# Scan output copied between the second head's exponentials, the bound taken behind the states, four quarter units of a projection moved behind the scan

## The chip, the cores and the metric

The kernel runs on one core of a Trainium2 chip. The metric is the device time of one execution in microseconds (us); lower is better.

## The reference

The input is x of 8 images x 512 channels x 32 x 32 pixels. Four layers follow one another, each as x = x + layer(group norm of x). Cut to what matters here, the second one is a state-space block over the 1024 pixels of each image:

```python
xz = silu(einsum('oc,bchw->bohw', in_proj_w, x) + in_proj_b)     # 512 -> 1536 channels
x_ssm, res, gate = split(xz, 3)
xf = silu(conv3(x_ssm))                                           # depthwise, along the pixels
dt, B_t, C_t = from(dbc_w @ xf)                                   # per head: 1 + 8 + 8 rows; dt by softplus
# two heads of 256 channels, each over its own permutation of the pixels:
h = exp(dt * A) * h + dt * B_t * x_t                              # 8 states per channel
y_t = sum(h * C_t) + D * x_t
y = unpermuted(y) * silu(gate) + res
out = silu(out_proj_w @ y + out_proj_b)
```

The first layer is a 1x1 projection joined with 25 local correlations, the third and fourth are 1x1 projections of 512 to 512 channels.

## The kernel before, in words

Each engine (TensorE, VectorE, ScalarE, GpSimd, SyncE) has a program written out by hand; semaphores alone order the engines against each other. Images 0 to 7 are worked one after another, with parts of image m+1 (loads, statistics, first layer) inside image m. A projection in f32 is done as three f16 passes (`w_hi*hi`, `w_hi*lo`, `w_lo*hi`).

**The in-projection as filler.** Its 24 units (a unit is 128 output channels by 512 pixels, 4 chunks of 128 input channels) are cut into 96 quarter units of three matmuls each. `piece(n)` takes the next n quarters on TensorE, `filler(n)` the next 4n; they are strewn between the steps of the convolution and of the scan. ScalarE's own `filler(n)` evacuates the next n whole units (`in_evac`), with Silu.

**The scan.** The sequence is cut into 8 chunks of 128 tokens. For each head, rows are scattered to DRAM in permuted order by 8 indirect DMAs of GpSimd, read back (`scanrows`), and then:
- VectorE makes exponents (L1511), ScalarE takes their exponentials (`scan_exp`, L713), VectorE multiplies (L1519, L1524) and makes the near part (`scan_near`, `scan_blocks`, ending at L1540); GpSimd spreads that into a diagonal block (`diagonal`, L469).
- TensorE transposes factors (`factor_rows`, L1837), multiplies them (`scan_inner`); VectorE chains the states over the chunks and adds the diagonal (`scan_states`: L1567, L1570, and L1553 twice, once for each half of the chunks).
- TensorE forms the output (`scan_y`): chunk pairs j = 0 to 3 go by turns to PSUM banks 3 and 4; pairs 2 and 3 wait until ScalarE has copied pairs 0 and 1 out (`scan_y` of ScalarE, L727, semaphore `y_ev`).
- SyncE writes every copied pair to DRAM (`d_y`), and GpSimd gathers the rows of a head back in pixel order by 8 indirect DMAs (`gather`, L480; semaphores `y_in00` and `y_in01` for the halves of head 0, `y_in10` and `y_in11` for head 1). On GpSimd stand in this order: `diagonal(0)`, `diagonal(1)`, `gather(0)`, `gather(1)`. `gather(h)` waits for the four writes of its head.
- TensorE transposes the gathered rows (`y_chunk(k, half)`, L1917), in the order (0,0), (1,0), (0,1), (1,1) and, later, (2,0), (3,0), (2,1), (3,1); k < 2 is head 0. Then the out-projection (`out_part`) follows.

**The bound.** VectorE takes the largest absolute value of head 0's output (`y_largest`, L1064); TensorE turns the column into a row (L1900), VectorE reduces it, TensorE spreads it to all partitions (`bound_all`), and VectorE makes a power of two of it (`y_scale`), by which y is scaled before it is split into two f16 parts (`y_high` on ScalarE, `y_low` on VectorE).

SyncE issues the load of the next image's x when the last `scan_y` of head 1 has been formed (`y_mm`) and its last write has been issued.

Of the kernel before, what the change touches and what calls it, by code (L numbers as in the profile page):

```python
# [13 lines left out]
KC = C // P  # L14
HALF = 512
NT = N // P
# [63 lines left out]
def build(nc, d):  # L80
    at, packed = constants()
    with ExitStack() as ctx:
        def sb(name, shape, dt=F32):
            return ctx.enter_context(nc.sbuf_tensor(name, shape, dt))

        def sem(name):
            return ctx.enter_context(nc.semaphore(name))
# [11 lines left out]
        def const(name):  # L99
            o, n = at[name]  # L100
            return cst[:, o:o + n]

        ident, upto, after, after8 = map(const, ("ident", "upto", "after", "after8"))
# [25 lines left out]
        y_bound = sb("y_bound", [P, 8])  # L129
# [46 lines left out]
        bound_row = ps[7][0:1, 3 * P:4 * P]  # L176
        bound_all = ps[7][:, 336:337]
# [34 lines left out]
        s = {n: sem(n) for n in names + gn_names}  # L212
# [18 lines left out]
        ROUNDS = 3  # L231
# [4 lines left out]
        def wait(eng, name, m, n):  # L236

            if n:
                eng.wait_ge(s[name], m * per[name] + n)
# [281 lines left out]
        def _(eng):  # L521
# [74 lines left out]
            def y_high(m, n):  # L596

                k, half = gate_order[n]
                wait(eng, "y_res", m, n + 1)
                wait(eng, "w_scl", m, 4 * ROUNDS + 4)  # L600
                act(y_pair[:, k, half, 0, :], gate[:, k, half * HALF:(half + 1) * HALF], ACT.Copy, scale=y_bound[:, 2:3]).then_inc(s["y_hi"], 1)
# [50 lines left out]
            def image(m, z, last=False):  # L652
# [5 lines left out]
                def filler(n):  # L658
                    for _ in range(n):
                        in_evac(m, next(fill))  # L660
# [45 lines left out]
                def scan_decays(h):  # L706
                    wait(eng, "fac_arg", m, 3 * h + 3)
                    act(gam[:, h, :], ps[7][0:S, 320:328], ACT.Exp, scale=a_col[:, h:h + 1]).then_inc(s["fac_gam"], 1)

                def scan_exp(h, n):  # L710
                    factor = (pfac, qfac, arg8[:, :, :].rearrange("p a s -> p (a s)"))[n]
                    wait(eng, "fac_arg", m, 3 * h + n + 1)
                    act(factor, factor, ACT.Exp).then_inc(s["fac_exp"], 1)  # L713
# [11 lines left out]
                def scan_y(h, j):  # L725
                    wait(eng, "y_mm", m, 4 * h + j + 1)
                    act(yscan[:, h, 2 * j:2 * j + 2, :], ps[3 + j % 2][:, :].rearrange("p (c d) -> p c d", c=2),  # L727
                        ACT.Copy).then_inc(s["y_ev"], 1)
# [4 lines left out]
                scan_factors(0)  # L733
                filler(2)

                scan_exp(1, 0)
                scan_exp(1, 1)
                scan_y(0, 0)
                scan_exp(1, 2)
                scan_y(0, 1)  # L740
                scan_decays(1)
                scan_y(0, 2)
                scan_y(0, 3)
                scan_factors(1)
                filler(3)
                for j in range(4):
                    scan_y(1, j)
                y_high(m, 0)
                y_high(m, 1)
                filler(1)  # L750
                y_high(m, 2)
# [65 lines left out]
        def _(eng):  # L817
# [4 lines left out]
            m = mob[:, 0:8].rearrange("p (h c) -> p h c", h=HEADS)  # L822
# [3 lines left out]
            c = 1  # L826
# [234 lines left out]
            def y_largest(m):  # L1061

                wait(eng, "y_ev", m, 4)
                eng.tensor_reduce(y_bound[:, 7:8], yscan[:, 0], AX.XY, ALU.max, apply_absolute_value=True).then_inc(s["w_maxc"], 1)  # L1064
# [172 lines left out]
            def image(m, z, last=False):  # L1237
# [81 lines left out]
                scan_factors(m, 1, z)  # L1319
                scan_near(m, 1)  # L1320
                scan_blocks(m, 1)
                y_largest(m)
                scan_states(m, 1)
                y_scale(m)

                def gated(n):
# [199 lines left out]
            def scan_blocks(m, h):  # L1526

                wait(eng, "fac_exp", m, 3 * h + 3)
                wait(eng, "fac_c", m, (T8 + 1) * (h + 1))
                a8 = arg8[:, :, :].rearrange("p (c t) s -> p c t s", c=NT)  # L1530
                TT(a8, a8, near_c, ALU.mult).then_inc(s["fac_8"], 1)
                wait(eng, "fac_8", m, 4 * h + 1)
                wait(eng, "fac_diag", m, h)
                eng.tensor_reduce(md8[:, :], arg8[:, :, :], AX.X, ALU.add).then_inc(s["fac_8"], 1)
                wait(eng, "fac_8", m, 4 * h + 2)
                m8 = md8[:, :].rearrange("p (c t) -> p c t", c=NT)
                TT(m8, m8, const("within8").unsqueeze(1).broadcast_to([P, NT, T8]), ALU.mult).then_inc(s["fac_8"], 1)
                wait(eng, "fac_8", m, 4 * h + 3)

                TT(m8, m8, deq8[:, h, :].unsqueeze(1).broadcast_to([P, NT, T8]), ALU.add).then_inc(s["fac_8"], 1)  # L1540

            def scan_states(m, h):

                far = FAR_GROUP[h] * S
                hp = slice(far, far + S)

                def whole_chunks(half):

                    if half == 0:
                        wait(eng, "fac_diag", m, h + 1)  # L1550
                    wait(eng, "mm_m", m, 2 * h + half + 1)
                    c = slice(half * HALF, (half + 1) * HALF)
                    TT(mmat[:, c], ps[m_bank[h] + half][:, :], diag[:, c], ALU.add).then_inc(s["m_ev"], 1)  # L1553

                if h == 0:
                    wait(eng, "h_zero", m, 1)
                else:
                    wait(eng, "y_mm", m, 4 * h)
                for c in range(NT - 1):
                    if c == 4:  # L1560
                        whole_chunks(0)
                    wait(eng, "dh_mm", m, 4 * h + c // 2 + 1)
                    inc = ps[dh_bank(h, c)][32 * (c % 4):32 * (c % 4) + S, (c % 2) * DH:(c % 2 + 1) * DH]
                    if c == 1:
                        wait(eng, "fac_gam", m, h + 1)
                    if c == 0:
                        eng.tensor_copy(hst[hp, 0, :], inc).then_inc(s["h_st"], 1)  # L1567
                    else:
                        wait(eng, "h_st", m, 7 * h + c)
                        STT(hst[hp, c, :], hst[hp, c - 1, :], gam[:, h, c:c + 1], inc, ALU.mult, ALU.add).then_inc(s["h_st"], 1)  # L1570

                whole_chunks(1)
# [37 lines left out]
            split(0, 1, 2)  # L1610
            split(0, 1, 3)
            images(eng, image)


        @block.tensor
        def _(eng):
            def mm(out, lhsT, rhs, start, stop, **kw):
                return eng.matmul(out, lhsT, rhs, start=start, stop=stop, skip_group_check=True, **kw)  # L1618
# [114 lines left out]
            def image(m, z, last=False):  # L1733
# [23 lines left out]
                def piece(n):  # L1757
                    for _ in range(n):
                        in_step(*next(steps))

                def filler(n):
                    piece(KC * n)
# [34 lines left out]
                else:  # L1797
                    filler(2)
                tokens(2)
                filler(1)  # L1800
                tokens(3)
                filler(5)
                if not (first or last):
                    gn_sum(m + 1, 0)
                filler(4)
# [58 lines left out]
                        ins.then_inc(s["mm_m"], 1)  # L1864
                    state_products(h, range(4, NT - 1))

                def scan_y(h):

                    r = rows4[:, h]
                    for c in range(NT):  # L1870
                        j = c // 2
                        if c == 0:
                            wait(eng, "m_ev", m, 2 * h + 1)
                        if c == (4, 2)[h]:
                            wait(eng, "m_ev", m, 2 * h + 2)
                        if j >= 2:
                            wait(eng, "y_ev", m, 4 * h + j - 1)
                        out = ps[3 + j % 2][:, (c % 2) * DH:(c % 2 + 1) * DH]
                        ins = mm(out, mmat[:, c * P:(c + 1) * P], r[:, c, 0:DH], True, c == 0)
                        if c > 0:  # L1880
                            wait(eng, "h_st", m, 7 * h + c)
                            ins = mm(out, qT[:, c * P:(c + 1) * P], hst[:, c - 1, :], False, True)
                        if c % 2 == 1:
                            ins.then_inc(s["y_mm"], 1)
# [11 lines left out]
                piece(2)  # L1896
                factor_rows(1, 1)
                scan_inner(1)
                wait(eng, "w_maxc", m, ROUNDS + 1)
                eng.transpose(bound_row, y_bound[:, 7:8], ident).then_inc(s["w_maxt"], 1)  # L1900
                piece(6)
                wait(eng, "w_maxr", m, 2 * ROUNDS + 3)
                mm(bound_all, const("ones")[0:1, :], y_bound[0:1, 1:2], True, True).then_inc(s["w_maxb"], 1)
                scan_y(1)

                def y_chunk(k, half):

# [22 lines left out]

                for n in range(4):
                    y_chunk(*gate_order[n])
                piece(4)
                wait(eng, "in_evac", m, 23)
                if first:
                    eng.wait_ge(s["w_lo_rest"], 2)
# [159 lines left out]
```

## Time and profile before

| | us |
|---|---|
| three runs | 1746.6, 1747.64, 1761.05 (median 1747.64) |
| the profiled execution | 1750.19 |
| its span in the trace | 1748.4 |
| TensorE busy | 1651.4 (94%) |
| VectorE, ScalarE, GpSimd busy | 1147.0 (66%), 892.9 (51%), 413.1 (24%) |

The trace is of the profiled execution; it is 2.55 us above the median of the runs, 1.8 us of it outside the span. Times in the trace count from the span's start. Image 1 (the second) is the one shown in what follows; its scan lies between 370 and 430 us. In a row of the order of instructions, a number in square brackets is the idle time of the engine before it and what ended it.

### The profile page before, as it was taken

The numbers are of one execution on the slowest core, as the hardware profiler recorded it, in microseconds if no ns is written. First come the engines' busy times: TensorE is split into PE (matmuls) and PEld (weight loads), VectorE is DVE, ScalarE is ACT, GpSimd is POOL, SyncE is SP. The second block draws the span as 40 slices with busy tenths as digits, with TensorE's granted clock in tenths as the row PEclk, the third lists the DMA queues.
The fourth block names the chain that finished last, engine by engine and source line by source line (L and its number), as shares of the span: only waits on it lengthen the run. The fifth ranks groups of instructions, "written<-read, shape, count | busy, mean of one in ns | idle before, by whom it ended". The sixth has DMA issues, their size and how long they took to land.

```text
span 1748.4 us, 24401 instructions
## 1 busy us (share of the span) xinstructions
PE 1651.4 (94%) x8693; PEld 927.0 (53%) x8693; DVE 1147.0 (66%) x2472; ACT 892.9 (51%) x1091; POOL 413.1 (24%) x423
## 2 busy tenths in 40 slices
PE   4689899999999999999999999999999999999988
PEld 3254554555545655456545565455554565545643
DVE  6878776557855676647865568565775576662775
ACT  4647353565355654455634645356525555445542
POOL 0304311044021331133220341204402142113220
PEclk9889999999999999999999999999999999999999
DMA  6203410134102331223211341023410233112301
GB/s 207 94 0 103 145 28 13 73 127 145 40 25 89 114 118 40 74 92 105 95 21 73 127 139 34 14 85 120 140 40 36 84 117 109 40 48 75 102 25 49
DMA packets 124078, 140.16 MB, mean 80 GB/s; under 512 B 52259, under 2 KB 101475, under 8 KB 123950
## 3 DMA queue, kind: packets, MB, share of 16 engines
q1 hardware_dynamic: 109902, 103.18, 18.6%
q0 software_dynamic: 12288, 34.68, 5.9%
q8 instruction: 75, 1.23, 0.3%
q10 hardware_dynamic: 1760, 0.64, 0.2%
q14 instruction: 53, 0.43, 0.1%
HBM read 78.46 MB, written 60.01 MB: 79 GB/s over the span
## 4 chain that ended last, share of the span: by engine, by line
PE 64%; DVE 10%; issue 9%; POOL 9%; DMA 4%; ACT 3%; SPq 0%; DVEq 0%; POOLq 0%; ACTq 0%
PE bank L1618 61%; POOL d_scan L463 6%; DMA rows<-d_y,rank 1%; POOL rows L480 1%; DVE bn L913 1%; DMA d_y<-buf_b 1%; PE bank L1786 1%; POOL work L469 1%; DVE gate L1136 1%; PE bank L1917 1%; PE bank L1837 1%; DVE res L1260 1%; DVE res L1258 1%; DMA rows<-d_scan 1%; ACT res L643 1%
## 5 line engine op out<-in xcount | busy, mean ns | idle before, releaser
L1618 PE MATMUL bank<-buf_a,win_hi 128*128 128x512 f16 x1536 | 461.9, 383 | 8.2 <-DVE buf_a L985 8.1
L1618 PE MATMUL bank<-buf_a,win_lo 128*128 128x512 f16 x768 | 293.6, 382 | 0.0
L1618 PE MATMUL bank<-buf_b,w_hi 128*128 128x512 f16 x960 | 288.1, 382 | 2.3 <-DVE buf_b L985 2.3
L1618 PEld LDWEIGHTS bank<-buf_a,win_hi 128*128 128x128 f16 x1536 | 149.5, 99 | 174.5 <-DVE buf_a L985 10.9
L463 POOL DMA_INDIRECT d_scan<-rows,rank x128 | 125.3, 979 | 347.3 <-ACT rows L648 304.7
L1618 PE MATMUL bank<-buf_b,w_lo 128*128 128x512 f16 x480 | 183.2, 382 | 0.0
L1618 PE MATMUL bank<-buf_a,w_hi 128*128 128x512 f16 x576 | 171.3, 379 | 1.4 <-DVE x_odd L1228 1.3
L1618 PEld LDWEIGHTS bank<-buf_b,w_hi 128*128 128x128 f16 x960 | 94.0, 99 | 112.5 <-DVE buf_b L985 3.0
L480 POOL DMA_INDIRECT rows<-d_y,rank x128 | 125.8, 983 | 97.8 <-DMA d_y<-buf_b 61.6
L1618 PEld LDWEIGHTS bank<-buf_a,win_lo 128*128 128x128 f16 x768 | 75.7, 99 | 92.4 <-issue 3.0
L1618 PE MATMUL bank<-gate,w_out 128*128 128x512 f32 x256 | 120.2, 602 | 1.1 <-DVE gate L1341 1.1
L407 POOL TENSOR_TENSOR st<-st,minus_half 128x4 f32<-128x4 f32 x30 | 30.9, 1029 | 335.9 <-DVE st L971 250.0
L1618 PE MATMUL bank<-buf_a,w_lo 128*128 128x512 f16 x288 | 109.1, 379 | 0.0
L985 DVE TENSOR_TENSOR buf_a<-work,buf_a 128x1024 f16<-128x1024 f32 x68 | 83.0, 1221 | 29.7 <-ACT work L567 29.6
L985 DVE TENSOR_TENSOR buf_b<-work,buf_b 128x1024 f16<-128x1024 f32 x60 | 73.4, 1223 | 41.6 <-ACT work L567 33.4
L635 ACT ACTIVATE buf_b<-bank,par 128x512 f32<-128x512 f32 x64 | 49.6, 776 | 89.2 <-PE bank L1618 89.1
L623 ACT ACTIVATE work<-bank,par,y_bound 128x512 f32<-128x512 f32 x64 | 48.7, 773 | 81.4 <-PE bank L1618 79.1
L1618 PEld LDWEIGHTS bank<-buf_a,w_hi 128*128 128x128 f16 x576 | 56.1, 99 | 64.0 <-DVE x_odd L1228 1.8
L605 ACT ACTIVATE corr<-bank 96x512 f16<-96x512 f32 x16 | 9.5, 591 | 153.6 <-PE bank L1688 153.6
L1618 PE MATMUL bank<-rows,work 128*128 128x256 f32 x256 | 75.9, 389 | 12.2 <-ACT buf_b L727 12.2
L1618 PE MATMUL bank<-buf_a 128*128 128x256 f16 (+1 forms) x768 | 83.0, 269 | 2.8 <-DVE buf_a L985 2.1
L1256 DVE TENSOR_SCALAR res<-buf_b,par 128x1024 f32<-128x1024 f32 x28 | 22.8, 813 | 91.6 <-ACT buf_b L635 91.6
(253 smaller groups left out, 3068.9 us busy)
## 6 DMA issues: line engine op xcount, KB each, us to landing
rows<-d_scan SPq DMA_DIRECT2D x16, 1092.0 KB, 5.8
d_y<-buf_b SPq DMA_DIRECT2D x64, 256.0 KB, 2.2
work<-in_x SPq DMA_DIRECT2D x24, 512.0 KB, 4.5
d_gram<-rows SPq DMA_DIRECT2D x32, 260.0 KB, 2.4
x_even<-in_x SPq DMA_DIRECT2D x16, 512.0 KB, 5.5
x_odd<-in_x SPq DMA_DIRECT2D x16, 512.0 KB, 5.4
out_x<-x_even SPq DMA_DIRECT2D x16, 512.0 KB, 3.1
out_x<-x_odd SPq DMA_DIRECT2D x16, 512.0 KB, 2.6
```

The lines of the kernel that those rows point to most:

```text
L407: eng.tensor_tensor(st[g][:, :, 4], st[g][:, :, 3], minus_half.broadcast_to([P, KC]), ALU.pow).then_inc(s[f"gn_rstd{g}"], 1)
L463: eng.indirect_dma_start(d_scan[h], bass.IndirectOffsetOnAxis(ap=rank[:, h, t:t + 1], axis=0), rows4[:, h, t, :], None).then_inc(s[f"scatt ...
L469: eng.tensor_tensor(diag.rearrange("p (c b t) -> p c b t", c=NT, t=T8), md8[:, :].rearrange("p (c t) -> p c t", c=NT).unsqueeze(2).broadca ...
L480: eng.indirect_dma_start(ytok[h][:, t, :], None, d_y[h], bass.IndirectOffsetOnAxis(ap=rank[:, h, t:t + 1], axis=0)).then_inc(s[f"y_in{h}{2 ...
L623: act(tmp[:, u % 3, :], ps[out_bank[u]][:, :], ACT.Silu, bias=par[:, BOUT + o:BOUT + o + 1], scale=y_bound[:, 4:5]).then_inc(s["out_evac"], 1)
L635: act(dst, ps[in_bank[q]][:, :], ACT.Silu, bias=par[:, col:col + 1], scale=inv("in")).then_inc(s["in_evac"], 1)
L643: act(conv_out[:, k % 2, :], conv_out[:, k % 2, :], ACT.Silu).then_inc(s["conv_act"], 1)
L913: eng.bn_stats(bn[g][:, k, half, :], x[:, k, half * HALF:(half + 1) * HALF]).then_inc(s[f"gn_raw{g}"], 1)
L985: TT(lo[:, k, :], normed[:, k % 2, :], hi[:, k, :], ALU.subtract).then_inc(s[f"gn_split{g}"], 1)
L1136: TS(cmp_row[:, :, start:start + n], others, own[:, t:t + 1], 0.0, op, ALU.add, counts[:, a, q:q + 1]).then_inc(s["p_count"], 1)
L1256: TS(dst, src[:, 1:N + 1], w[1], par[:, BCONV + k:BCONV + k + 1], ALU.mult, ALU.add).then_inc(s["conv_mac"], 1)
L1618: return eng.matmul(out, lhsT, rhs, start=start, stop=stop, skip_group_check=True, **kw)
```

## The change

On ScalarE, the copies of head 0's pairs 0, 1 and 2 stand ahead of, between and behind the first two exponentials of head 1 (before, the first copy stood behind two exponentials). On VectorE, `y_largest` stands behind the states of head 1. On TensorE, one quarter unit goes from behind to ahead of `tokens(3)`; the column of the bound is turned between pairs 2 and 3 of head 1's output, the bound is spread behind the first `y_chunk`, and of the six quarters ahead of head 1's output two stay, four go behind the first four `y_chunk`s, where there were four. One `in_evac` of ScalarE goes along.

```diff
@@ ScalarE, image
+                scan_y(0, 0)
                 scan_exp(1, 0)
+                scan_y(0, 1)
                 scan_exp(1, 1)
-                scan_y(0, 0)
+                scan_y(0, 2)
                 scan_exp(1, 2)
-                scan_y(0, 1)
                 scan_decays(1)
-                scan_y(0, 2)
                 scan_y(0, 3)
                 scan_factors(1)
-                filler(3)
+                filler(2)
                 for j in range(4):
                     scan_y(1, j)
                 y_high(m, 0)
+                filler(1)
                 y_high(m, 1)
@@ VectorE, image
                 scan_blocks(m, 1)
+                scan_states(m, 1)
                 y_largest(m)
-                scan_states(m, 1)
                 y_scale(m)
@@ TensorE, image
                 tokens(2)
-                filler(1)
+                piece(KC + 1)
                 tokens(3)
-                filler(5)
+                piece(5 * KC - 1)
...
+                def bound_across():
+
+                    wait(eng, "w_maxc", m, ROUNDS + 1)
+                    eng.transpose(bound_row, y_bound[:, 7:8], ident).then_inc(s["w_maxt"], 1)
+
-                def scan_y(h):
+                def scan_y(h, between=None):
                     r = rows4[:, h]
                     for c in range(NT):
+                        if c == NT - 2 and between:
+                            between()
...
                 scan_inner(1)
-                wait(eng, "w_maxc", m, ROUNDS + 1)
-                eng.transpose(bound_row, y_bound[:, 7:8], ident).then_inc(s["w_maxt"], 1)
-                piece(6)
-                wait(eng, "w_maxr", m, 2 * ROUNDS + 3)
-                mm(bound_all, const("ones")[0:1, :], y_bound[0:1, 1:2], True, True).then_inc(s["w_maxb"], 1)
-                scan_y(1)
+                piece(2)
+                scan_y(1, bound_across)
...
                 for n in range(4):
                     y_chunk(*gate_order[n])
-                piece(4)
+                    if n == 0:
+                        wait(eng, "w_maxr", m, 2 * ROUNDS + 3)
+                        mm(bound_all, const("ones")[0:1, :], y_bound[0:1, 1:2], True, True).then_inc(s["w_maxb"], 1)
+                piece(8)
                 wait(eng, "in_evac", m, 23)
```

On ScalarE, in an image of the loop (L635 evacuates the in-projection, L713 are the exponentials, `buf_b` of L727 takes the copies, `fac_arg` says that VectorE's exponents are there), before:

```order
L635 ACTIVATE res<-bank,par 128x512 [waits in_done]
L239 REGISTER_ALU
L713 ACT_TABLE_LOAD
L713 ACTIVATE x_even<-x_even 128x1024 [waits fac_arg]
L239 REGISTER_ALU
L713 ACTIVATE x_even<-x_even 128x1024 [waits fac_arg]
L727 ACTIVATE buf_b<-bank 128x512 [waits y_mm]
```

and now:

```order
L635 ACTIVATE res<-bank,par 128x512 [waits in_done]
L727 ACTIVATE buf_b<-bank 128x512 [waits y_mm]
L239 REGISTER_ALU
L713 ACT_TABLE_LOAD
L713 ACTIVATE x_even<-x_even 128x1024 [waits fac_arg]
L727 ACTIVATE buf_b<-bank 128x512 [waits y_mm]
L239 REGISTER_ALU
L713 ACTIVATE x_even<-x_even 128x1024 [waits fac_arg]
```

The first copy, with its wait, stands ahead of the load of the exponential's table as well as of the exponential.

On TensorE, behind the last pair of head 1's output (L1917, now L1921, are the `y_chunk`s, `win_hi` belongs to a quarter unit), before:

```order
L1917 MATMUL bank<-cst,rows 128x128 [waits y_in00]
L1917 MATMUL bank<-cst,rows 128x128 x3
L1917 MATMUL bank<-cst,rows 128x128 [waits y_in00,y_ev]
L1917 MATMUL bank<-cst,rows 128x128 x3
L1917 MATMUL bank<-cst,rows 128x128 [waits y_in01]
```

and now:

```order
L1921 MATMUL bank<-cst,rows 128x128 [waits y_in00]
L1921 MATMUL bank<-cst,rows 128x128 x3
L239 ISA
L1619 MATMUL bank<-y_bound,cst 128x1 [waits w_maxr]
L1921 MATMUL bank<-cst,rows 128x128 [waits y_in00,y_ev]
L1921 MATMUL bank<-cst,rows 128x128 x3
L1921 MATMUL bank<-cst,rows 128x128 [waits y_in01]
```

The spreading of the bound came in between; the third `y_chunk` is the first to wait for the second half of gather 0 in both.

## Rows read from the trace of the kernel before

**Rows 1.** Waits of TensorE, whole run: engine line, waited for: total us, times, longest.

```profile
PE bank L1618 <- ACT buf_b L727: 12.2, 8, 2.0
PE bank L1618 <- ACT res L643: 10.5, 9, 7.9
...
PE bank L1917 <- DMA rows<-d_y,rank: 9.2, 8, 2.1
...
PE bank L1917 <- ACT buf_b L727: 2.0, 8, 0.3
```

**Rows 2.** TensorE's instructions in order of time, image 1: start, us, operation.

```profile
389.91 1.03 PE L1618 MATMUL bank<-rows,work 128*128 128x256 f32 x4
...
395.07 0.67 PE L1618 MATMUL bank<-rows,work 128*128 128x256 f32 x2 [1.98 <-ACT buf_b L727]
...
409.20 1.13 PE L1618 MATMUL bank<-rows,work 128*128 128x256 f32 x4
...
416.63 1.53 PE L1917 MATMUL bank<-cst,rows 128*128 128x128 f32 x12 [0.25 <-ACT buf_b L727]
418.00 0.59 PE L1618 MATMUL bank<-buf_a,win_hi 128*128 128x512 f16 x2
...
420.59 0.59 PE L1618 MATMUL bank<-res,wout_hi 128*128 128x512 f16 x2
...
426.66 1.09 PE L1917 MATMUL bank<-cst,rows 128*128 128x128 f32 x8 [0.72 <-DMA rows<-d_y,rank]
```

**Rows 3.** ScalarE's instructions in order of time, image 1.

```profile
383.61 1.28 ACT L635 ACT_TABLE_LOAD   x1
384.91 1.45 ACT L635 ACTIVATE res<-bank,par 128x512 f32<-128x512 f32 x2
...
392.25 2.19 ACT L713 ACTIVATE x_even<-x_even 128x1024 f32<-128x1024 f32 x2 [4.60 <-DVE x_even L1511]
...
410.80 0.60 ACT L727 ACTIVATE buf_b<-bank 128x512 f32<-128x512 f32 x1 [1.02 <-PE bank L1618]
...
415.98 0.60 ACT L727 ACTIVATE buf_b<-bank 128x512 f32<-128x512 f32 x1 [1.13 <-PE bank L1618]
```

**Rows 4.** VectorE's instructions in order of time, image 1.

```profile
400.10 2.28 DVE L1064 TENSOR_REDUCE y_bound<-buf_b 128x1 f32<-128x2048 f32 x1
402.46 0.41 DVE L1567 COPY work<-bank 8x256 f32<-8x256 f32 x1
...
406.55 0.69 DVE L1553 TENSOR_TENSOR work<-bank,work 128x512 f32<-128x512 f32 x1
```

**Rows 5.** GpSimd's instructions in order of time, image 1.

```profile
400.35 1.97 POOL L469 TENSOR_TENSOR work<-md,cst 128x1024 f32<-128x1024 f32 x1 [12.10 <-DVE md L1540]
...
411.30 0.95 POOL L480 DMA_INDIRECT rows<-d_y,rank  x1 [0.30 <-issue]
419.74 1.05 POOL L480 DMA_INDIRECT rows<-d_y,rank  x1 [7.50 <-DMA d_y<-buf_b]
```

**Rows 6.** SyncE's issues in order of time, image 1.

```profile
417.06 1.85 SPq L374 DMA_DIRECT2D x_even<-in_x  x4
```

**Rows 7.** DMA queues, 413.9 to 414.2, then 422 to 423: packets, MB, share.

```profile
q0 software_dynamic: 11, 0.01, 8.3%
...
q1 hardware_dynamic: 107, 0.40, 100.0%
```

**Rows 8.** Stretches: length, busy us of PE, PEld, DVE, ACT, POOL, granted clock, DMA.

```profile
395.20:398.60 3.40, 3.40 (x16) 2.93 (x17) 3.33 (x20) 1.85 (x4) 0.00 (x0) 1.00 0.47 158
1011.60:1013.70 2.10, 0.20 (x1) 0.00 (x0) 2.10 (x3) 1.95 (x3) 0.00 (x0) 1.00 0.00 0
1014.50:1017.80 3.30, 3.30 (x9) 2.61 (x8) 3.20 (x20) 1.25 (x4) 0.00 (x0) 0.50 0.47 159
```

**Rows 9.** Chain of work that ended last, images 1 and 4: start, us.

```profile
395.07 3.69 PE bank L1618 x16
...
1013.77 5.38 PE bank L1618 x16
```

## The prediction

> **What bounds the kernel now.** I read the list of TensorE's waits first, since that engine is busy nearly throughout and whatever it doesn't wait for costs it nothing. In each image four waits belong to the stretch that the change touches [rows 1]: for a copy of head 0's output (12.2 us in 8), for the convolution ahead of `tokens(3)` (10.5 less one of 7.9, so 2.6 in 8), for the gather of head 1 (9.2 in 8) and for the last copy of head 1 (2.0 in 8). Together 26.0 us, 1.5% of the time: the ceiling of any gain here. Then I read TensorE, ScalarE, VectorE and GpSimd in order of time through one scan, image 1, to see what ends last at each wait [rows 2 to 6]. The reader is to see that behind the scan two chains run beside TensorE: the copies and gather 1, and the one from VectorE's near part over the diagonal block to gather 0.
>
> **The change part by part.** All in image 1, start to start.
>
> *The quarter ahead of `tokens(3)`.* Four quarters take 420.59 - 418.00 = 2.59 us [rows 2], one 0.65. It covers the wait of 0.33 and pushes `tokens(3)` back by 0.32; TensorE comes 0.33 earlier to the scan. What hangs on `tokens(3)` (dt, scatter, masks) is later by 0.32, covered by the fillers, since no wait of TensorE for masks stands in [rows 1]; uncovered it would cost 2.6 in all.
>
> *The copies.* TensorE begins head 0's output at 389.91 - 0.33 = 389.58. Head 1 shows how long the first pair takes until its copy begins: 410.80 - 409.20 = 1.60 [rows 2, 3]. So copy 0 runs from 391.18 to 391.78, and pair 2, which TensorE reaches at 389.58 + 395.07 - 1.98 - 389.91 = 392.76, no longer waits: the 1.98 is gone. But before, the exponential's table was loaded in the 4.60 in which ScalarE waited for VectorE [rows 3]. Now the load stands behind the copy: 1.28, and the next activation 0.02 later (383.61 and 384.91), so the exponential begins at 393.08 instead of 392.25, **0.83 later**. Pair 3 waits for copy 1, behind that exponential (half of 2.19): 394.78, where TensorE is at 394.49 (a pair takes (415.98 - 410.80) / 3 = 1.73). The 1.98 becomes 0.3. In the mean image the wait was 12.2 / 8 = 1.53, TensorE came 0.45 later against the exponentials, and they are held 0.45 longer.
>
> By the Trainium skill, ScalarE: Activation LUTs, What ACT_TABLE_LOAD costs, a switch of tables costs a drain of some 1.4 us besides the load of 1.28; by that the sum below would be some 11 us higher. The activation 0.02 behind the load [rows 3] speaks against it here.
>
> *The bound behind the states.* VectorE multiplies straight behind the exponentials, so its near part ends 0.83 later, at 400.93 instead of 400.10; but the states now begin there and not behind 2.28 us of maximum (402.46) [rows 4]. Their second half is added 406.55 + 0.69 - 402.46 = 4.78 later, at 405.7. TensorE, with four quarters fewer in its way, has pair 0 of head 1 done at about 405.3, and pair 1, whose bank holds that second half, begins at 405.7 instead of 409.20 + 1.30 = 410.5. From there all of head 1 is **4.8 earlier**: last copy 411.2 instead of 415.98 [rows 3], gather 1 and the load of x with it. The maximum ends by 408.1, ahead of its turn on TensorE (409.2). VectorE waits for the spread bound until about 411.8, with the gate products queued behind it; the out-projection wants their low parts from 421 on, 9 us later: nothing. The moved evacuation holds `y_high` 1 to 3 until a unit is done at 418.7; the second out-part wants its low part at 423: nothing, and 0.7 if that cover went.
>
> *Gather 0.* GpSimd's order is diagonal(1), gather 0. Diagonal(1) waits for VectorE's near part (400.35), so it and gather 0 are **0.83 later**: the eighth issue goes from 411.30 to 412.13 [rows 5]. Its last packets lay at 413.9 to 414.2, 2.9 behind the issue [rows 7]; now they land at about 415.1. Before, TensorE came to the third `y_chunk` at 416.63 + 0.5 = 417.13 and found the rows there. Now it comes 4.8 earlier, at 412.3 or 412.4, and **waits about 2.7 us**. For the 2.9 the ends are 2.7 and, with x's load on the queues, over 3.3: gather 1's first issue at 419.74 had no packet until 423, while x's took the whole of the DMA engines [rows 5 to 7]. I take 2.9, as x's load will be issued half a us behind the eighth gather.
>
> *The quarters behind.* From the third `y_chunk` (415.1 instead of 417.13, 2.0 earlier) eight quarters follow instead of four, 2.59 more. So the out-projection begins 0.6 later, at 421.2, and TensorE reaches `y_chunk(2,0)` at 426.66 - 0.72 + 0.6 = 426.5. There gather 1, 4.8 earlier, has landed: the wait of 0.72 is gone, and the place is passed 0.1 us earlier than before. In the mean image the wait that goes is 9.2 / 8 = 1.15, 0.43 more, and the exponentials take 0.45 back: again -0.1. The four waits have been gathered into one, and their sum stays: **8 x -0.1 = -1 us**.
>
> *The clock.* What remains is what one long wait does to TensorE's clock. Beside image 1's 1.98 the clock stayed at 2.4 GHz (granted 1.00). In image 4 a wait of 2.1 was followed by a stretch of 3.3 us at 0.50, which is 1.2 GHz [rows 8], and the 16 matmuls behind it took 5.38 instead of 3.69, **1.7 us more** [rows 9]. From 150 us on there are eight waits as long as these two or longer, and behind six of them the granted clock is 0.50; behind the shorter ones never. The new wait is 2.7, with a short one (0.25, for the last copy) just ahead. So I take six in eight, 1.6 each as some of a slow stretch may fall into the wait: 8 x 0.75 x 1.6 = **+9.6 us**. Two slow stretches of before, image 4's and one in image 6 at the gather of head 1, lose their cause: **-3.3**.
>
> By the Trainium skill, TensorE: Matmul & The Clock Gate, HAM oscillation — how this bites in real kernels, a wait that returns in every round is followed by the low clock in every round. By it the term is 8 x 1.7 = 13.6 and the time 4 us higher; the rows have six in eight.
>
> Sum: 1750.19 - 1 - 3.3 + 9.6 = 1755.5 for a profiled execution; the one of before was 2.55 above the median, so **1753**.
>
> **The rivals.** *The clock holds.* Image 1's 1.98 speaks for it, six of eight longer waits against. Then 1750.2 - 1 - 3.3 - 2.6 = 1743, and with gather 0 landing 0.5 sooner (the exponentials less late) 1739.
>
> *x's load overtakes gather 0* (slower). If the load of x, which now starts 4.8 earlier, is issued ahead of the eighth gather's issue, its packets fill the DMA engines as at 422 to 423 [rows 7], and the rows land some 2.3 us later in the seven images with a load: +16. The wait grows to 5 us, and all seven are followed by one or two slow stretches, +1.7 to 3.4 each instead of 1.2: +4 to +15. That gives 1773 to 1784. The point from which it decides is x's issue against the eighth gather's: before 417.06 against 411.30, now some 412.5 against 412.1. A narrow margin, but packets of a load come some us behind its issue too.
>
> *The change brings its waits away* (faster). If the exponentials were not held, gather 0 would land 0.83 to 1.28 sooner, 7 to 10 us in all; with the clock holding, 1734. For over 1% all 26 us would have to go but 8; the eight quarters behind gather 0 are against that.
>
> That the copies don't move can't be: the order shows them ahead of the exponentials.
>
> **How the numbers follow.** Forecast 1753: 0.63. Clock holds, 1743: 0.25. x's load overtakes: 0.08. Exponentials not held: 0.04. The terms that I bound: gather's landing up to +1 us in each image (+8), all eight followed by the low clock at 1.7 (+4), which with the forecast gives 1765; downward no slow stretch and landing sooner, 1739 to 1740. So 1740 to 1766. About 1% (17.5 us) is what a measurement tells from no change: below 1730 only if most of the ceiling is had, 0.03; above 1765 the overtaken gather and the forecast's tail, 0.11; within, 0.86.
>
> **What would show it.** In the changed kernel: a table load between the first copy and the first exponential, no idle time ahead of it; the wait of 1.98 at pair 2 gone; diagonal(1) about 0.8 later against the head's start; a wait of TensorE of 2 to 4 us for `rows<-d_y,rank` at the third `y_chunk` in every image, none at `y_chunk(2,0)`; granted clock 0.50 behind most of these. I am wrong if that wait is short or absent (gather 0 isn't late), if it is 5 us (x's load overtakes), or if the clock stays up behind all.

## The result, and the profile of the changed kernel

The changed kernel takes **1785.97 us** (median of 4 runs, 1784.56 to 1790.11) where the kernel before takes 1747.29: a ratio of **1.0206, 95% interval 1.0153 to 1.0259**. It is slower, since the whole interval lies above 1%, and it lies 20 us above the range; whether it is more than 2% slower the interval leaves open. The profiled execution took 1785.72 us, its span is 1783.9; by the prediction's sum it should have been 1755.5. Beside the experiments below the kernel before had medians of 1751 to 1752, so they are compared by their ratios.

The waits of TensorE over the whole run, in the same view as [rows 1]:

```profile
PE bank L1921 <- DMA rows<-d_y,rank: 36.7, 8, 6.0
...
PE bank L1619 <- ACT res L643: 8.1, 2, 7.9
...
PE bank L1619 <- DVE work L1554: 4.7, 8, 0.7
...
PE bank L1619 <- DVE mv L1487: 2.7, 3, 1.5
```

The waits for copies (12.2 and 2.0) are gone, and so are those of 0.33 for the convolution ahead of `tokens(3)` (8.1 in 2 instead of 10.5 in 9). In their place stands one: 36.7 us in 8 for a gather instead of 9.2. Two small ones are new: 0.6 in each image for the second half of the states, and 2.7 in three images for head 1's masks.

TensorE in image 1 in order of time, as in [rows 2]. Everything in this image is later than in the trace before, since image 0 took longer; the origin to compare by is the start of head 0's output, forecast at 389.58 and here at 392.72, so 3.14 is added to each time that the prediction names.

```profile
392.72 1.03 PE L1619 MATMUL bank<-rows,work 128*128 128x256 f32 x4
...
409.17 0.70 PE L1619 MATMUL bank<-rows,work 128*128 128x256 f32 x2 [0.55 <-DVE work L1554]
...
415.42 0.66 PE L1921 MATMUL bank<-cst,rows 128*128 128x128 f32 x4
420.50 1.97 PE L1921 MATMUL bank<-cst,rows 128*128 128x128 f32 x8 [4.42 <-DMA rows<-d_y,rank]
422.26 1.06 PE L1619 MATMUL bank<-buf_a,win_hi 128*128 128x512 f16 x2
...
429.07 0.59 PE L1619 MATMUL bank<-res,wout_hi 128*128 128x512 f16 x2
...
434.25 1.04 PE L1921 MATMUL bank<-cst,rows 128*128 128x128 f32 x8
```

ScalarE in the same image, as in [rows 3]: first copy, table load, first exponential, last copy of head 1.

```profile
394.22 0.60 ACT L727 ACTIVATE buf_b<-bank 128x512 f32<-128x512 f32 x1 [5.05 <-PE bank L1619]
394.83 1.28 ACT L713 ACT_TABLE_LOAD   x1
396.13 1.06 ACT L713 ACTIVATE x_even<-x_even 128x1024 f32<-128x1024 f32 x1
...
414.77 0.60 ACT L727 ACTIVATE buf_b<-bank 128x512 f32<-128x512 f32 x1 [1.24 <-PE bank L1619]
```

GpSimd, as in [rows 5], and below it SyncE, as in [rows 6]:

```profile
404.22 1.97 POOL L469 TENSOR_TENSOR work<-md,cst 128x1024 f32<-128x1024 f32 x1 [12.90 <-DVE md L1541]
...
415.18 0.95 POOL L480 DMA_INDIRECT rows<-d_y,rank  x1 [0.31 <-issue]
419.55 1.11 POOL L480 DMA_INDIRECT rows<-d_y,rank  x1 [3.43 <-DMA d_y<-buf_b]
```

```profile
394.84 20.91 SPq L368 DMA_DIRECT2D d_y<-buf_b  x8
415.85 3.07 SPq L374 DMA_DIRECT2D x_even<-in_x  x4
```

Up to the issues, all is within half a us of where the prediction put it (3.14 added): first copy 394.32 forecast and 394.22 measured, first exponential 396.22 and 396.13, pair 1 of head 1 408.84 and 409.17, last copy 414.34 and 414.77, the eighth gather's issue 415.27 and 415.18, the load of x 415.64 and 415.85. Then it parts. (Gather 1's first issue, which was to be 4.8 earlier like the rest, at 418.08, comes at 419.55: the store that it waits for lands late too.) The chain of waits shows the eighth gather's landing as the step that ends last (start, us, what):

```profile
415.18 5.28 DMA rows<-d_y,rank
420.45 0.04 issue
420.50 1.97 PE bank L1921 x8
422.46 11.95 PE bank L1619 x48
```

It takes 5.28 us where 2.9 was taken, and TensorE waits 4.42 instead of 2.7. The DMA queues between that issue and that landing (packets, MB, share of the 16 engines' time) are those of [rows 7]:

```profile
q1 hardware_dynamic: 668, 1.09, 63.6%
q0 software_dynamic: 102, 0.26, 22.8%
```

The gathers (q0) move a quarter of what SyncE's queue (q1) moves beside them. In the other images the eighth gather lands 4.4 us (image 0) to 6.8 us behind its issue, in the mean of the seven with a load of x 5.7; in the last image, which has none, 3.4. The longest, in image 5, and the last:

```profile
rows<-d_y,rank POOLq DMA_INDIRECT x1, 6.8
...
rows<-d_y,rank POOLq DMA_INDIRECT x1, 3.4
```

The stretches behind these waits, images 0 to 7, in the columns of [rows 8] (granted clock after POOL's); of the eight the second, the last and the sum stand here:

```profile
418.70:425.50 6.80, 5.00 (x16) 2.91 (x17) 2.52 (x4) 0.00 (x0) 4.73 (x5) 0.50 0.99 366
...
1688.50:1691.80 3.30, 3.30 (x12) 1.59 (x11) 1.96 (x4) 0.00 (x0) 2.69 (x3) 0.50 0.26 76
sum 50.50, PE 36.32 PEld 21.19 DVE 18.76 ACT 1.27 POOL 37.33; mean PE 4.54 PEld 2.65 DVE 2.35 ACT 0.16 POOL 4.67
```

At all eight waits TensorE's clock goes low (0.50, which is 1.2 GHz), seven times for 6.7 to 6.8 us; in image 1 it falls at 418.7, 1.8 us ahead of the wait's end, so part of a stretch is waiting. TensorE is busy 36.32 us in the eight; at 2.4 GHz the same work takes half (experiment 8 shows it), so the low clock costs **18.2 us** in all. TensorE's totals over the whole span say the same: it is busy 1668.7 us instead of 1651.4 with the same work, 17.3 more, and idle 18.2 more.

### The profile page after: what moved, and what is told of

Its sections match the earlier page's. It is cut to its first block, busy times and chain, and to the rows that moved or that the text cites. A ratio compares the mean times of both kernels' runs of the same rounds, so it can differ in the third digit from the quotient of the medians.

```text
span 1783.9 us, 24401 instructions
## 1 busy us (share of the span) xinstructions
PE 1668.7 (94%) x8693; PEld 934.7 (52%) x8693; DVE 1148.4 (64%) x2472; ACT 888.6 (50%) x1091; POOL 412.7 (23%) x423
## 3 DMA queue, kind: packets, MB, share of 16 engines
q1 hardware_dynamic: 109902, 103.18, 18.2%
## 4 chain that ended last, share of the span: by engine, by line
PE 71%; DVE 8%; issue 6%; POOL 6%; DMA 6%; ACT 3%; POOLq 0%; SPq 0%; DVEq 0%; ACTq 0%
PE bank L1619 67%; POOL rows L480 3%; DMA rows<-d_y,rank 2%; POOL d_scan L463 2%; DMA rows<-d_scan 2%; PE bank L1921 2%; PE bank L1787 1%; DVE bn L914 1%; DVE gate L1137 1%; DMA d_scan<-rows,rank 1%; PE bank L1838 1%; DVE wmax L884 1%; DMA x_even<-in_x 1%; ACT work L567 0%; POOL work L469 0%
## 5 line engine op out<-in xcount | busy, mean ns | idle before, releaser
L1619 PE MATMUL bank<-buf_a,win_hi 128*128 128x512 f16 x1536 | 469.7, 388 | 8.2 <-DVE buf_a L986 8.1
L635 ACT ACTIVATE res<-bank,par 128x512 f32<-128x512 f32 x64 | 48.8, 776 | 107.5 <-PE bank L1619 107.3
L635 ACT ACTIVATE buf_b<-bank,par 128x512 f32<-128x512 f32 x64 | 49.7, 777 | 89.4 <-PE bank L1619 89.4
L1619 PEld LDWEIGHTS bank<-buf_a 128*128 128x128 f16 x768 | 74.9, 102 | 15.3 <-issue 6.4
```

The lines of the kernel that those rows point to most:

```text
L635: act(dst, ps[in_bank[q]][:, :], ACT.Silu, bias=par[:, col:col + 1], scale=inv("in")).then_inc(s["in_evac"], 1)
```

## The experiments

**Theory 1**, from the trace above: the loss is gather 0, on which TensorE now waits; its landing is delayed by what SyncE's queue moves at the same time, and the clock falls behind the wait. **Theory 2**: gather 0 would land as late without that traffic, or the loss lies elsewhere, as in the held exponentials alone.

**1. The load of x held until gather 0 has landed.** Changed kernel, with one wait on SyncE:

```
                     wait(eng, "y_mm", m, 4 * HEADS)
+                    wait(eng, "y_in01", m, 8 * NT)
                     for k in range(KC):
                         eng.dma_start(X[1 - z][:, k, :], ...)
```

> SyncE waits for gather 0 to land before it issues the load of x. Theory 1 (the load of x, issued 0.6 us behind the eighth gather, delays its landing, and the long wait halves TensorE's clock): the eighth gather lands 3 to 4 us after its issue instead of 5.3 to 6.8, the wait at the third transpose falls from 4.6 to about 2.2 us, one slow stretch or none follows: 1753 to 1761 us. Theory 2 (gather 0 is late because the exponentials are held): the load plays no part, 1780 to 1788.

Measured 1770.64 us, ratio 1.0104 (1.0086 to 1.0123): half of the loss is gone, between what the theories expected. TensorE's waits and the load's place in image 1:

```profile
PE bank L1922 <- DMA rows<-d_y,rank: 26.5, 8, 4.0
```

```profile
419.24 1.78 SPq L375 DMA_DIRECT2D x_even<-in_x  x4
```

The DMA queues from the eighth issue to the landing, and that landing:

```profile
q1 hardware_dynamic: 496, 0.48, 35.2%
...
rows<-d_y,rank POOLq DMA_INDIRECT x1, 3.9
```

The eighth gather lands 3.9 us behind its issue instead of 5.3, and not 2.9. So the load is a cause, and something else delays the gather too. What is left on SyncE's queue are head 1's stores, the last four `d_y<-buf_b`. The first of them is issued 5.9 us ahead of the eighth gather; before the change it was issued 0.1 us behind it. The prediction never weighed them. The waits here are 2.6 to 4.0 us long, and the low clock comes at six of the eight.

**2. Four of the eight quarters put into the wait.** Changed kernel; the text after the spread of the bound:

```
+                    if n == 1:
+                        piece(4)
-                piece(8)
+                piece(4)
```

> Four of the eight quarter units go ahead of the third transpose, into the wait. Theory 1: the wait is set by the landing, so it falls by their 2.6 us to about 2, and the slow clock mostly stays away: 1749 to 1757. Rival (TensorE has too much to do behind the scan whatever its order, and the wait only moves behind the quarters): within 5 us of the changed kernel's 1786.

Measured 1755.01, ratio 1.0021 (1.0007 to 1.0035). Nearly all of the loss is gone, though the gather lands as late as in the changed kernel (5.9 us behind its issue in image 1): TensorE works meanwhile, and its clock falls behind the wait in four images of eight, for 3.4 us each. The wait that is left in image 1:

```profile
416.06 1.09 PE L1921 MATMUL bank<-cst,rows 128*128 128x128 f32 x8 [2.44 <-DMA rows<-d_y,rank]
```

**3 and 8. The wait filled with unused matmuls.** Changed kernel with 48, then 100 matmuls of 128 columns into an idle bank, behind the second `y_chunk`; nothing reads what they write.

```
+                    if n == 1:
+                        for _ in range(48):
+                            mm(ps[0][:, 0:P], w_hi["in"][:, 0, 0:P], w_hi["in"][:, 1, 0:P], True, True)
```

> 48 matmuls of 128 columns, whose result nobody uses, stand ahead of the third transpose and fill 2.7 us of the wait; the order of the work is untouched. If the slow clock is a term of its own (2.3 us in six images, less in two): about 1771, with a granted clock of 1.00 behind most waits. If the clock costs nothing here: 1784 to 1788.

> The changed kernel with 100 matmuls of 128 columns, on data that is there, into an unused bank behind the second y_chunk, where TensorE waits 4.6 us for gather 0; they compute nothing that is used. Theory 1 (2.35 us per image are the low clock that follows the wait): with the wait filled the granted clock stays at 1.00 behind the third y_chunk and the time falls by 15 to 20 us, 1766 to 1771. Theory 2 (all of the loss is the wait itself): 1784 to 1788.

Measured 1781.36 with 48, ratio 1.0165 (1.0145 to 1.0186), and 1772.89 with 100, ratio 1.0131 (1.0107 to 1.0155). The 48 cover about 2.8 us of the wait and leave 17.5 us of it in seven images, and the low clock still comes in five; the time lies between the two expectations, so they settle little. The 100 fill it. TensorE in image 1, and the stretch behind the fill:

```profile
413.81 5.75 PE L1619 MATMUL bank<-win_hi 128*128 128x128 f16 x100
419.39 1.04 PE L1921 MATMUL bank<-cst,rows 128*128 128x128 f32 x8
```

```profile
419.30:424.50 5.20, 5.20 (x33) 2.92 (x31) 1.40 (x3) 1.39 (x2) 3.98 (x5) 1.00 0.86 330
```

and the stretch of the same length from the same place in the changed kernel:

```profile
420.40:425.60 5.20, 5.10 (x16) 2.91 (x17) 1.39 (x2) 0.00 (x0) 3.98 (x5) 0.51 0.97 379
```

The granted clock is 1.00 with the fill and TensorE does 33 matmuls in 5.20 us, where the changed kernel, at the low clock, did 16. The gather lands no sooner, and the quarters begin no earlier, but run faster; the median falls by 13 us, 2 less than theory 1 had at least. The fill is longer than the wait in some images (in the last image, which has no load of x, by some 2.7 us), so the clock's whole part is rather the 18 that the stretches give.

**4. The copies alone**, in the kernel before: only ScalarE's new order.

> The kernel before with the new order of copies and exponentials alone. Theory 1: the exponentials are held 0.5 to 1.5 us and gather 0 with them, but the third transpose still comes later than the landing; TensorE's wait at pair 2 goes and comes back at the bound: 1745 to 1751, as before. Theory 2 (held exponentials are the cost): 1757 or more.

Measured 1758.27, ratio 1.0041 (1.0021 to 1.0061): a small loss, not the gain of its 12 us of waits. It misses theory 1 and lies in the range of theory 2, though the loss is 7 us and not the changed kernel's 36. TensorE's waits:

```profile
PE bank L1917 <- DMA rows<-d_y,rank: 12.3, 9, 2.8
...
PE bank L1618 <- DVE y_bound L1073: 9.8, 8, 1.5
...
PE bank L1900 <- DVE y_bound L1064: 4.0, 8, 0.6
```

The waits for copies (12.2) have become waits for the bound (13.8), since the maximum stands on VectorE behind the near part and so behind the held exponentials. The waits for gathers grow from 9.2 to 12.3: in images 2, 4 and 6 TensorE waits 2.8 us at `y_chunk(2,0)`, and the low clock follows each time.

**5. The table loaded ahead of the first copy.** Changed kernel with an exponential of one column on a tile of its own:

```
+                act(warm, const("ones")[:, 0:1], ACT.Exp)
                 scan_y(0, 0)
                 scan_exp(1, 0)
```

> The changed kernel with one exponential of 128 values on a tile of its own, ahead of the first copy of head 0's output, so that the table is loaded there. Theory 1 (the path through the first exponential of head 1, the near part, diagonal(1) and gather 0 sets the third y_chunk, so each us that the exponentials come earlier is given back once per image): they come some 0.8 us earlier in each of eight images, 1775 to 1780 us. Theory 2 (gather 0's landing is set by the stores and the load of x that run beside it, wherever it is issued): within 3 us of the changed kernel's 1786. The rival that the held exponentials are the main loss: 1750.

Measured 1771.27, ratio 1.0116 (1.009 to 1.0142): 15 us less than the changed kernel, more than theory 1's 6 to 11, though the two intervals leave room for these. ScalarE in image 1:

```profile
394.21 0.60 ACT L728 ACTIVATE buf_b<-bank 128x512 f32<-128x512 f32 x1 [3.54 <-PE bank L1621]
395.51 1.06 ACT L714 ACTIVATE x_even<-x_even 128x1024 f32<-128x1024 f32 x1 [0.70 <-DVE x_even L1514]
```

The exponential comes 0.61 sooner behind the same copy, and now waits for its data; the eighth gather is issued as much sooner. In this image it lands later all the same (6.7 us behind its issue, a wait of 5.8); over the run the waits are 34.0 us instead of 36.7. Two images have half, and the last none, of the low stretch that they had, which is probably the rest. The held exponentials are a part of the loss, not the main one.

**7. Stores and load held.** Changed kernel, SyncE waiting ahead of the first store of head 1:

```
                         wait(eng, "y_ev", m, 4 * h + j + 1)
+                        if h == 1 and j == 0:
+                            wait(eng, "y_in01", m, 8 * NT)
                         eng.dma_start(d_y[h]...)
```

> The changed kernel with SyncE waiting for gather 0's landing ahead of the four stores of head 1's output, and so ahead of the load of x too. Theory 1 (what delays the landing is traffic on the same 16 DMA engines: the stores as well as the load): the eighth gather lands 2.7 to 3.3 us behind its issue, as before the change, against 5.3 to 6.8 in the changed kernel and 3.9 to 4.8 with the load alone held; the wait at the third y_chunk falls to 2.5 to 3.2 us. Gather 1 then starts some 4 us later, and if it lands behind the quarters a second wait opens at y_chunk(2,0): 1760 to 1772 in all. Theory 2 (gather 0 is slow by its own later place, not by the traffic): it stays at 3.9 us or more.

Measured 1763.19, ratio 1.0074 (1.0048 to 1.01). The DMA queues from the eighth issue (414.04) to the landing in image 1:

```profile
q0 software_dynamic: 96, 0.26, 31.8%
issues: line engine op xcount, KB each, median us to landing
rows<-d_y,rank POOLq DMA_INDIRECT x1, 2.7
```

The same gather with nothing of SyncE's beside it lands 2.7 us behind its issue, against 3.9 with the stores and 5.3 with stores and load. In the mean of images 0 to 6 these are 2.9, 4.2 and 5.7. That is theory 1. TensorE at the third `y_chunk` and at `y_chunk(2,0)`:

```profile
416.79 1.09 PE L1923 MATMUL bank<-cst,rows 128*128 128x128 f32 x8 [1.85 <-DMA rows<-d_y,rank]
...
429.39 1.09 PE L1923 MATMUL bank<-cst,rows 128*128 128x128 f32 x8 [1.14 <-DMA rows<-d_y,rank]
```

The first wait is 1.85 instead of 4.42; the second is the price, since gather 1 now waits for the held stores.

**9. The old order of exponentials and copies.** Changed kernel with ScalarE's order of before.

> The changed kernel with ScalarE's order of before: head 1's exponentials two ahead of the copies again, the rest of the change kept. Theory 1 (the path through the exponentials and the traffic that meets gather 0 set the third y_chunk): the wait of some 2 us at pair 2 comes back, but it stands ahead of the place where TensorE waits for gather 0 anyway; gather 0 is issued 0.8 to 1.3 us sooner, so 1772 to 1780. Theory 2 (the copies' earlier start is worth what it was forecast at): losing it costs 12 us, 1795 or more.

Measured 1752.87 (1742.51 to 1766.27, 10 runs), ratio 1.001 (0.9978 to 1.0042). Both expectations missed, theory 1's by 19 us. TensorE's waits, and its two places in image 1:

```profile
PE bank L1619 <- ACT buf_b L727: 11.3, 8, 2.7
PE bank L1921 <- DMA rows<-d_y,rank: 10.4, 6, 2.9
```

```profile
391.20 0.67 PE L1619 MATMUL bank<-rows,work 128*128 128x256 f32 x2 [1.61 <-ACT buf_b L727]
...
411.80 1.09 PE L1921 MATMUL bank<-cst,rows 128*128 128x128 f32 x8 [1.46 <-DMA rows<-d_y,rank]
```

From the start of head 0's output (386.41), gather 0's eighth issue is 21.0 behind, against 22.5 in the changed kernel, and the load of x is 0.6 later. So the gather is 2.0 us further ahead of the load, and head 1's stores start 2 to 3 us later against it; it lands 4.3 behind its issue instead of 5.3, and one wait of 4.42 becomes two of 1.6 and 1.5, with no low clock behind either in this image. My expectation had counted the earlier issue alone.

**10. The four quarters back ahead of head 1's output.** Changed kernel, `piece(6)` ahead of `scan_y(1, bound_across)` instead of `piece(2)`, and `piece(4)` instead of `piece(8)`.

> The changed kernel with the four quarters that were moved behind the scan back where they were, ahead of head 1's output (six and four instead of two and eight). Theory 1 (it is these four, taken from the time in which gather 0 is under way, that make TensorE wait, and that bring head 1's stores and the load of x onto gather 0): TensorE comes 2.6 us later to the third y_chunk, stores and load start 2.6 later, the eighth gather lands 1 to 2 us sooner, the wait falls from 4.6 to 1.5 or less and most low stretches go: 1748 to 1756. Theory 2 (the copies and the bound are as much to blame): 1765 or more.

Measured 1742.71, ratio 0.9949 (0.9932 to 0.9966): below the kernel before, and below theory 1's range. TensorE's waits for gathers:

```profile
PE bank L1921 <- DMA rows<-d_y,rank: 16.7, 13, 2.3
```

The waits are shorter than 2.4 us each, and of images 1 to 6 only one has a low stretch. The eighth gather still lands 4.5 us behind its issue in image 1, with head 1's stores beside it; but TensorE comes to it later and waits 1.95 us instead of 4.42.

**12. The bound alone**, in the kernel before: maximum behind the states, transpose between head 1's pairs, spread behind the first `y_chunk`, all quarters as before.

> The kernel before with the bound alone moved: the maximum behind the states, its transpose between the pairs of head 1's output, its spread behind the first y_chunk; the quarters (two and six, then four) and ScalarE's order as before. Theory 1 (the move frees the states 2.3 us sooner, but TensorE comes to head 1's output no sooner, since six quarters stand ahead of it): within 4 us of the kernel before. Theory 2 (the copies alone were slow because the bound then stood in their way, and the bound's move gains by itself): 1740 to 1746.

Measured 1747.37, ratio 0.9979 (0.9963 to 0.9996): next to nothing, as theory 1 had it.

**6 and 11. The mends together.** Number 6 is the changed kernel with the edits of 1, 2 and 5; number 11 also puts the quarter ahead of `tokens(3)` back behind it (`piece(KC)` and `piece(5 * KC)`).

> The changed kernel with four of the eight quarters moved into the wait ahead of the third y_chunk, the load of x held until gather 0 has landed, and the table loaded ahead of the first copy. If the loss is a landing of gather 0 that TensorE waits for, with the load of x delaying it and the clock falling behind it, the three gains add: 1755 of the four quarters alone, less some 1.2 us of landing and 0.8 us of table per image, 1735 to 1742, under the kernel before. If the four quarters already hide everything, 1750 to 1755.

> The version with all three mends, with the quarter ahead of tokens(3) back behind it. In that version TensorE waits 4.7 us in five images for head 1's masks, which hang on tokens(3). Theory 1 (moving tokens(3) 0.3 us back opened that wait): it goes, and the 2.6 us of the convolution ahead of tokens(3) come back: 1734 to 1738. Theory 2 (the masks are late because TensorE comes to them sooner): that wait stays, 1739 to 1741.

Measured 1737.40 for number 6, ratio 0.9925 (0.9899 to 0.9951), and **1733.48** for number 11, ratio **0.9901 (0.9884 to 0.9918)**: the fastest here, some 17 us below the kernel before. Number 6 lies in the range expected. Number 11 goes a little lower than expected: the 4.7 us in five images for head 1's masks are gone. At the third `y_chunk` of image 1 its TensorE finds the gather all but landed:

```profile
412.20 1.09 PE L1924 MATMUL bank<-cst,rows 128*128 128x128 f32 x8 [0.18 <-DMA rows<-d_y,rank]
```

## Why the prediction was wrong

**The step that failed** is that of gather 0: "For the 2.9 the ends are 2.7 and, with x's load on the queues, over 3.3 ... I take 2.9, as x's load will be issued half a us behind the eighth gather." The eighth gather's issue was right to 0.1 us and the load's to 0.2. But the landing took 5.3 to 6.8 us in images 1 to 6. Experiments 1 and 7 show its parts: 2.7 is the price of the gather alone, head 1's stores at their new place add some 1.2 in image 1 and the load of x 1.3 more. The row of 2.9 hid this. Head 1's stores were beside the gather there too, 0.51 MB from 411.2 to 415 in the kernel before:

```profile
q1 hardware_dynamic: 525, 0.51, 39.5%
```

But the first of them was issued 0.1 us behind the eighth gather, and no packet was on the engines from 411.2 to 411.4; in the changed kernel SyncE's queue has 70% of their time when that gather is issued (415.1 to 415.3). The step that made all of head 1 "4.8 earlier" moved the stores too, and the sum kept the 2.9. That number was short for another reason as well: it is the end of the last packet, while TensorE waits for the landing, which in the changed kernel is told some 0.4 us later (no packet of the gather from 420.10 to 420.45).

The issue order, which the prediction made the point of decision ("now some 412.5 against 412.1"), decides nothing: the load is issued 0.67 behind the eighth gather, about as forecast, and still delays it. (Even that margin was luck: 4.8 us ahead of 417.06 is 412.3, not 412.5, and head 1 came 0.4 us late.) The sentence that stood beside it, that packets of a load come behind its issue, was taken as reassurance. But a gather's landing lies 2.7 us behind its issue at best; what counts is the whole of that time. By the Trainium skill, DMA: Bandwidth & Descriptors, SWDGE vs HWDGE vs iDMA, GpSimd's and SyncE's DMAs feed different queues inside each engine, and the engine goes round between them. The three landings agree with it: an earlier issue gave no precedence here.

Over the eight images the landings are 43.6 us in all (4.4, 5.3, 5.6, 5.5, 6.1, 6.8, 6.5 and 3.4) instead of 8 x 2.9: **+20.4**. The waits themselves are only 15.1 above eight times the forecast 2.7, since TensorE comes to them later than forecast, too (in image 1 pair 1 of head 1 begins 0.33 us late).

**The clock** was the right mechanism and was undersized: 18.2 us instead of 9.6, **+8.6**. The prediction took six of eight waits and one stretch of 3.3 us each; with waits of 2.4 to 6.0 us the low clock comes at all eight, and seven times for twice that length. Experiment 8 takes the stretches away and leaves the landing: 13 us. The discount to six of eight was right for waits as short as the one forecast: experiment 1, with 2.6 to 4.0 us, has six in eight. At the changed kernel's waits, all but one of them longer than 3.3 us, it did not hold. By the Trainium skill, TensorE: Matmul & The Clock Gate, HAM oscillation — how this bites in real kernels, the low clock follows a DMA wait of some 3 to 5 us in every round. In the changed kernel it did, eight of eight; in experiment 1 two waits of 3.1 us were not followed by it.

**The quarter ahead of `tokens(3)`**: the wait of 0.33 went, but the cover named for it did not hold. Masks were waited for, 2.7 us in three images (**+2.7**); the price that the prediction gave for lost cover was 2.6. Experiment 11 points the same way, as it is 4 us faster than number 6 and has no wait for masks; but the two intervals overlap.

The three make +31.7, against 30.2 between the profiled execution and the forecast of it. That they come so close is partly luck, since the landings are added up as if nothing else had moved.

**The copies** were right to 0.1 us in image 1, the 0.83 of hold as well: the exponential starts 0.02 behind the table load, so no drain beyond 1.28 showed here either. What the sum missed is that this hold is no private matter of 0.45 per image. Experiment 9 gives back hold and earlier copies together and regains all 34 us (by the ratios); 4 shows the same edit, without the rest, costing 7. The edits are not additive: 4, 12 and 10 show each of copies, bound, and both together (with the quarter ahead of `tokens(3)`) within 0.6% of the kernel before. 9 shows bound and moved quarters without the copies at the time of the kernel before. Of the versions run, only those with copies, bound and moved quarters together bring gather 0, all of head 1's stores and the load of x into the same few microseconds; the moved quarters alone, or with the copies and without the bound, were not run.

**The bound** did as forecast (pair 1 and the last copy within 0.4 us), and is worth nothing alone. **The quarters behind**: no wait is left at `y_chunk(2,0)`, as forecast; but taken out of the time in which gather 0 is under way, they opened the wait that they then stood behind. Experiments 2 and 10 put them back ahead of it, at either place, and the loss is gone, though the gather still lands late in both.

The rival "x's load overtakes gather 0" named the place, the wait of 5 us and the second slow stretch, at 1773 to 1784, and is nearest to what came, 2 us short of it. It had 0.08 because its point of decision was set on the issue.

In number 9's profile gather 0 starts 5.0 and 5.5 us behind diagonal(1) in two images instead of 2.1, as in image 4 of the kernel before; there GpSimd waits 3.0 to 3.6 us for the landing of a store of head 0 (`d_y<-buf_b`), which the copies feed. What stays open: why this comes in some images only, and whether it is what spreads the runs of number 9 over 24 us. Nor was it tried apart whether the stores' packets or their bytes delay the gather.

## What to carry to other kernels

When a change pulls a chain of work forward, list the transfers that come forward with it and lay them over every other transfer that somebody waits for; a landing time read beside little traffic held only there, and issue order did not protect the gather here. Before moving filler work from ahead of a wait to behind it, ask which transfer it had been covering: the same four quarters, put back at either of two places, saved over 30 us. A wait that grows on TensorE can be paid a second time in its clock, here 18 us on top of 37 us of waits.

## What the runs showed of the hardware

One gather took 2.7 us from issue to landing alone, 3.9 beside stores on SyncE's queue, and 5.3 beside stores and a load that was issued behind it (image 1 of experiments 7 and 1 and of the changed kernel). In the mean of images 0 to 6 it took 2.9, 4.2 and 5.7. Matmuls whose result nobody reads, put where the changed kernel waits 4.42 us, kept the granted clock at 1.00, and the work behind them went at twice the rate (33 matmuls in 5.20 us against 16; experiment 8). I had not expected either to be so large.
